# Moving s between partition quadrants with SBUF transfers from SyncE, and turning it on VectorE

**Profiler page.** The page is one execution under the profiler, slowest core; times in us unless marked ns, Lnnn a source line. Parts: engine busy times, 40 slices in busy tenths (PEclk is TensorE's granted clock), DMA queues, the critical chain, the costliest instruction groups (busy, mean ns, idle before and its releaser), DMA issues.

```text
span 312.1 us, 7483 instructions; the slowest of 8 cores (303.5 to 312.1 us)
## 1 busy us (share of the span) xinstructions
PE 262.0 (84%) x3372; PEld 136.7 (44%) x3372; DVE 159.6 (51%) x235; ACT 123.9 (40%) x130; POOL 2.7 (1%) x10
## 2 busy tenths in 40 slices
PE   0365996999999999799998999999999988576660
PEld 0243663645655654557656566345333333222220
DVE  0341762547746746577886678554333314434431
ACT  1035241452444345143432514663475654323321
POOL 1000000000000000000000000000000000000000
PEclk9999997999999999989999999999999999999995
DMA  5999196435854764507437160034499998999996
GB/s 147 315 302 318 45 240 166 135 101 181 262 160 127 259 223 151 170 8 263 144 129 271 43 231 2 2 138 167 167 382 356 351 342 355 361 357 354 355 351 274
DMA packets 22543, 67.92 MB, mean 218 GB/s; under 512 B 1776, under 2 KB 1904, under 8 KB 18416
## 3 DMA queue, kind: packets, MB, share of 16 engines
q1 hardware_dynamic: 22016, 67.12, 63.1%
q10 hardware_dynamic: 496, 0.34, 0.5%
HBM read 33.89 MB, written 33.55 MB: 216 GB/s over the span
## 4 chain that ended last, share of the span: by engine, by line
PE 67%; DMA 20%; DVE 4%; ACT 3%; issue 3%; ACTq 1%; SPq 0%; DVEq 0%
PE gram_ps L302 24%; PE conv_ps L256 19%; DMA out_steps<-out_s 17%; PE out_ps L287 5%; PE conv_ps L277 5%; PE conv_ps L353 4%; PE conv_ps L267 4%; DMA w0T<-w_t 3%; PE out_ps L353 3%; DVE out_s L529 2%; PE inv_ps L322 2%; DVE turned L509 1%; ACT out_s L454 1%; ACT r L426 1%; ACTq L414 1%
## 5 line engine op out<-in xcount | busy, mean ns | idle before, releaser
L302 PE MATMUL gram_ps<-turned 128*64 128x320 f32 x512 | 80.4, 450 | 3.2 <-issue 3.2
L509 DVE STREAM_TRANSPOSE turned<-xs 128x1024 f32<-128x1024 f32 x64 | 75.1, 1216 | 4.4 <-DMA xs<-x_steps 4.3
L256 PE MATMUL conv_ps<-xs,w0T 32*64 32x256 f32 x2048 | 62.4, 385 | 17.2 <-DMA w0T<-w_t 12.6
L256 PEld LDWEIGHTS conv_ps<-xs,w0T 32*64 32x64 f32 x2048 | 47.3, 134 | 28.0 <-issue 21.2
L353 PE MATMUL conv_ps<-s_all,proj 64*128 64x512 f32 x168 | 44.9, 625 | 10.6 <-ACT out_s L454 9.1
L302 PEld LDWEIGHTS gram_ps<-turned 128*64 128x64 f32 x512 | 36.4, 140 | 39.6 <-issue 18.6
L426 ACT ACTIVATE r<-conv_ps,bn_bias,bn_scale 128x1024 f32<-128x1024 f32 x16 | 19.3, 1205 | 77.2 <-PE conv_ps L256 77.2
L454 ACT ACTIVATE out_s<-conv_ps 128x1024 f32<-128x1024 f32 x32 | 32.4, 1022 | 32.8 <-DMA out_steps<-out_s 19.2
L516 DVE TENSOR_TENSOR s_all<-r,o 128x1024 f32<-128x1024 f32 x16 | 19.5, 1219 | 38.2 <-ACT o L440 38.2
L440 ACT ACTIVATE o<-conv_ps,bn_bias,bn_scale 128x1024 f32<-128x1024 f32 x16 | 19.3, 1204 | 41.4 <-PE conv_ps L277 41.4
L520 DVE COPY turned<-out_ps 128x1024 f32<-128x1024 f32 x16 | 19.6, 1225 | 22.5 <-PE out_ps L287 22.5
(11 more groups left out here) (62 smaller groups left out, 100.0 us busy)
## 6 DMA issues: line engine op xcount, KB each, us to landing
xs<-x_steps SPq DMA_DIRECT2D x64, 512.0 KB, 7.1
out_steps<-out_s SPq DMA_DIRECT2D x32, 1024.0 KB, 6.9
w0T<-w_t ACTq DMA_DIRECT2D x4, 64.0 KB, 8.0
w<-w_t ACTq DMA_DIRECT2D x2, 32.0 KB, 7.5
vecs<-vec_cols ACTq DMA_DIRECT2D x1, 7.5 KB, 6.5
```

Source lines behind the costliest of these rows:

```text
L256: mm = nc.tensor.matmul(conv_ps[c * K:(c + 1) * K, i, 0:HALF], w0T[own, k, ct], xs[own, t % X_SLOTS, ct, k, c * HALF:(c + 1) * HALF], star ...
L302: mm = nc.tensor.matmul(gram_ps[c * K:(c + 1) * K, 0:GW], turned[:, t % 2, c * PER_HALF + q, C:GW], turned[:, t % 2, c * PER_HALF + q, :], ...
L509: nc.vector.transpose(turned[:, t % 2, own, 0:C].rearrange("p m (j b) -> p m j b", b=SIDE), xs[:, t % X_SLOTS].rearrange("p ct k (m a) -> ...
```

**Old kernel.**

| what | measured |
|---|---|
| time, median of 2 runs | 312.79 us (311.7 to 313.88) |
| the profiled execution | 313.9 us, its span 312.1 us (slowest core; others from 303.5) |
| TensorE matmul busy | 262.0 us, 84% |
| VectorE busy | 159.6 us, 51% |
| ScalarE busy | 123.9 us, 40% |
| VectorE a turn: x transposes (mean 1216 ns, x4), add (1219), copy of turned s (1225) | 4.86 + 1.22 + 1.23 us |
| VectorE busy in 137 to 166 us / 166 to 195 us (inverse of image 0 beside it) | 23.72 / 20.70 of 29 us |
| DMA from 218 us to the end, in slices of 7.8 us | 382 356 351 342 355 361 357 354 355 351 274 GB/s |
| DMA in the turns (79 to 108 us) | 209 GB/s, DMA engines busy 0.64 |
| chain that ended last | PE 67%, DMA 20%, DVE 4%, ACT 3% |

**Reference program.**

```python
residual = _bn_lrelu(_conv1x1(x, w0, b0), g0, be0, m0, v0)
out = _bn_lrelu(_conv1x1(residual, w1, b1), g1, be1, m1, v1)
out = _bn_lrelu(_conv1x1(out, w2, b2), g2, be2, m2, v2)
sub = out + residual
Vt = sub.reshape(b_, K, hw)                       # K = 64, hw = 16384
Vt = Vt / (L1_EPS + jnp.sum(jnp.abs(Vt), axis=2, keepdims=True))
mat = jnp.einsum('bkn,bjn->bkj', Vt, Vt)
mat_inv = jnp.linalg.inv(mat)
proj = jnp.einsum('bkj,bjn->bkn', mat_inv, Vt)
pf = jnp.einsum('bkn,bcn->bkc', proj, xf)         # xf: x as (b, 256, hw)
out = jnp.einsum('bkn,bkc->bcn', Vt, pf)          # (b, 256, hw)
```

**Modification.** s is laid out differently (image columns by quadrant, not interleaved). A step's s goes by sixteen transfers of 32 partitions x 1 KB, SBUF to SBUF, into `s_quads`, where VectorE turns it with one stream transpose straight into `turned`; the identity matmuls and the copy out of PSUM are gone. The x of a step comes in two loads of 1 MB, not four of 0.5 MB. Each step's Gram product is done in two halves, the second half a turn later than before. The third convolution comes first in a turn, writes to the PSUM banks that held the turned s, and ScalarE puts its result into `s_all`, where the sum is made in place. Ten output groups come ahead of the inverse of image 1, and 19 among its steps.

```diff
-LOADS = 16 * SPACED
-EARLY = 6
+EARLY = 10
+AMID = 19
+    LOADS = 16 * CT
+    MOVES = 16 * QUADS * HALVES * BLOCKS_OF_S
...
             def load_x(t):
                 wait(sp, conv0_done, t - X_SLOTS + 1)
                 wait(sp, xt_ready, PIECES * (t - X_SLOTS + 1))
-                for k in range(SPACED):
-                    spaced_in(t, k).then_inc(x_loaded[t % X_SLOTS], 16)
+                n = t % STEPS // HALVES * QUADS
+                rows = x_steps[t // STEPS, n:n + QUADS].rearrange("s (b k) ct h n -> (s b) k ct h n", k=SPACED)
+                for ct in range(CT):
+                    sp.dma_start(xs[:, t % X_SLOTS, ct], rows[:, :, ct, t % HALVES]
+                                 ).then_inc(x_loaded[t % X_SLOTS], 16)
+
+            def move_s(t):
+                sp.wait_ge(s_ready, t + 1)
+                wait(sp, s_transposed, t - 1)
+                for i in range(QUADS):
+                    for c in range(HALVES):
+                        for k in range(BLOCKS_OF_S):
+                            held = slice(c * K + k * SIDE, c * K + (k + 1) * SIDE)
+                            sp.dma_start(s_quads[i * SIDE:(i + 1) * SIDE, t % 2, c, k],
+                                         s_all[held, t, i * HALF:(i + 1) * HALF]
+                                         ).then_inc(s_placed[t % 2], 16)
...
-            for t in range(1, T):
+            for t in range(1, X_SLOTS):
                 load_x(t)
-            for j in range(STORES):
+            for t in range(T - 1):
+                move_s(t)
+                if t + X_SLOTS < T:
+                    load_x(t + X_SLOTS)
+            store(0)
+            store(1)
+            move_s(T - 1)
+            for j in range(2, STORES):
                 store(j)
...
             for turn in range(T):          # TensorE
+                if last is not None:
+                    conv2(last)
                 conv0(turn)
...
-                if old is not None:
-                    gram_of(old, range(0, 2))
+                if older is not None:
+                    gram_of(older, range(4, 6))
...
-                if last is not None:
-                    conv2(last)
                 conv1(turn)
...
                 if old is not None:
-                    gram_of(old, range(4, 6))
+                    gram_of(old, range(0, 4))
...
-                if last is not None:
-                    turn_s(last)
...
-            def evac_s(t):                 # VectorE
-                dve.wait_ge(s_turned, t + 1)
-                nc.vector.tensor_copy(
-                    turned[:, t % 2, :, C:GW].rearrange("p (c m) k -> p m c k", c=HALVES),
-                    out_ps[:].rearrange("p s (m c k) -> p (s m) c k", c=HALVES, k=K)
-                ).then_inc(s_evac, 1)
+            def turn_s(t):
+                dve.wait_ge(s_placed[t % 2], MOVES * (t // 2 + 1))
+                wait(dve, gram_done, HALVES * (t - 1))
+                nc.vector.transpose(
+                    turned[:, t % 2, :, C:GW].rearrange("p (c m) (k b) -> p m c k b", c=HALVES, b=SIDE),
+                    s_quads[:, t % 2].rearrange("p c k (m a) -> p m c k a", a=SIDE)).then_inc(s_transposed, 1)
```

More of the change, by code:

```diff
@@ L6 @@
 F32 = mybir.dt.float32
-BF16 = mybir.dt.bfloat16
 ACT = mybir.ActivationFunctionType
@@ L61, in projection_kernel @@
     OWN = GROUPS // B
-    INVERSE_TURN = STEPS + 2
+    INVERSE_TURN, INVERSE_PLACE = STEPS + 2, 4
+    BLOCKS_OF_S = K // SIDE
+    LOADS = 16 * CT
+    MOVES = 16 * QUADS * HALVES * BLOCKS_OF_S
     assert J == CT * SPACED
@@ L85, in projection_kernel @@
         turned = sb("turned", [P, 2, CHUNKS, GW])
+        s_quads = sb("s_quads", [P, 2, HALVES, BLOCKS_OF_S, HALF])
         r = sb("r", [P, 2, COLS])
         o1 = sb("o1", [P, COLS])
-        o2 = sb("o2", [P, COLS])
         s_all = sb("s_all", [P, T, COLS])
-        abs_out = sb("abs_out", [P, COLS], BF16)
         l1_parts = sb("l1_parts", [P, T])
@@ L133, in projection_kernel @@
         s_ready = sem("s_ready")
-        s_turned = sem("s_turned")
-        s_evac = sem("s_evac")
+        s_transposed = sem("s_transposed")
+        s_placed = [sem(f"s_placed{i}") for i in range(2)]
         xt_ready = sem("xt_ready")
@@ L164, in inverse_at @@
         def inverse_at(turn, place):
-            n = (turn - INVERSE_TURN) * PER_TURN + place
+            n = (turn - INVERSE_TURN) * PER_TURN + place - INVERSE_PLACE
             return n if 0 <= n < len(INVERSE) else None
@@ L185, in pair_of @@
         def pair_of(n):
-            return (0, 0, 1, 1, 1, 2)[n] if n < EARLY else n % PAIRS
+            return (0, 2, 0)[n] if n < 3 else (n + 1) % PAIRS
         def group_before(n):
             return max((m for m in range(n) if pair_of(m) == pair_of(n)), default=None)
-        assert inverse_at(T - 1, 0) is None
+        assert inverse_at(T - 1, 0) == len(INVERSE) - 1
         @block.sync
@@ L236, in _, with root_rows @@
                                     ).then_inc(root_ready, 1)
-            for b in range(B):
+            def root_rows(b):
                 pool.wait_ge(rows_summed, b + 1)
@@ L240, in _ @@
                                         ).then_inc(rows_rooted, 1)
+            for b in range(B):
+                root_rows(b)
         @block.tensor
@@ L247, in conv0 @@
                 wait(pe, o1_ready, t)
-                wait(pe, o2_ready, t - 1)
                 for k in range(SPACED):
@@ L272, in conv2 @@
                 pe.wait_ge(o1_ready, t + 1)
-                if t + 1 < T:
-                    pe.wait_ge(r_ready, t + 2)
+                wait(pe, o2_ready, t)
+                if t == T - 1:
+                    pe.wait_ge(out_evac["act"], 3)
                 for h, c in ((0, 0), (1, 1), (0, 1), (1, 0)):
                     own = slice(h * K, (h + 1) * K)
-                    mm = nc.tensor.matmul(conv_ps[c * K:(c + 1) * K, 2 + h, :], w12[own, 1],
+                    mm = nc.tensor.matmul(out_ps[c * K:(c + 1) * K, h, :], w12[own, 1],
                                           o1[own, c * CH:(c + 1) * CH], start=True, stop=True)
                 mm.then_inc(conv2_done, 1)
[L281 to L289, removed]
             def gram_of(t, qs):
@@ L293, in gram_of @@
                 if qs[0] == 0:
-                    pe.wait_ge(s_evac, t + 1)
+                    pe.wait_ge(s_transposed, t + 1)
                     pe.wait_ge(xt_ready, PIECES * t + PIECES // 2)
@@ L301, in gram_of @@
                     for c in range(HALVES):
+                        m = c * PER_HALF + q
                         mm = nc.tensor.matmul(gram_ps[c * K:(c + 1) * K, 0:GW],
-                                              turned[:, t % 2, c * PER_HALF + q, C:GW],
-                                              turned[:, t % 2, c * PER_HALF + q, :],
+                                              turned[:, t % 2, m, C:GW], turned[:, t % 2, m, :],
                                               start=(first and q == 0), stop=(last and q == PER_HALF - 1))
-                if qs[-1] == PER_HALF - 1:
+                if qs[-1] in (PER_HALF // 2 - 1, PER_HALF - 1):
                     mm.then_inc(gram_done, 1)
@@ L340, in output @@
                 if j % (HALVES * STEPS) == 0 and ct == 0:
+                    pe.wait_ge(s_ready, STEPS * (b + 1))
                     pe.wait_ge(proj_ready, HALVES * (b + 1))
-                if group_before(n) is None:
-                    pe.wait_ge(*((s_evac, T - 2), (o1_ready, T), (o2_ready, T))[pair_of(n)])
+                if n in (0, 5):
+                    pe.wait_ge(o2_ready, T - 1 + (n == 5))
+                elif n == 1:
+                    pe.wait_ge(r_ready, T)
+                elif n == 3:
+                    pe.wait_ge(o1_ready, T)
                 else:
                     pe.wait_ge(out_evac[taken_by(group_before(n))], taken_until(group_before(n)))
-                if n == EARLY:
-                    pe.wait_ge(s_evac, T)
                 pair = bank_pair(n)
-                by_quad = s_all[:, first:first + HALVES].rearrange("p h (m i a) -> p i h m a", i=QUADS, a=SIDE)
+                by_quad = s_all[:, first:first + HALVES].rearrange("p h (i n) -> p i h n", i=QUADS)
                 for c in range(HALVES):
@@ L359, in _ @@
             for turn in range(T):
-                last, old = step_at(turn, 1), step_at(turn, 2)
+                last, old, older = step_at(turn, 1), step_at(turn, 2), step_at(turn, 3)
                 def place(p):
@@ L364, in place @@
                         inverse(0, inverse_at(turn, p))
+                if last is not None:
+                    conv2(last)
+                place(0)
                 conv0(turn)
-                place(0)
+                place(1)
                 if turn == T - 1:
                     output(0)
-                if old is not None:
-                    gram_of(old, range(0, 2))
-                place(1)
-                if old is not None:
-                    gram_of(old, range(2, 4))
-                place(2)
```

(103 more changed lines are left out.)

**Predicted.** TensorE was taken to bound the turns and stores the end: 312.8 - 11.4 (earlier inverse of image 1) - 2.8 (one more megabyte stored) + 2 (given back) = 300.6; predicted 300.5 us, 293 to 309 in 8 cases of 10.

**After the run.** Change in run time: +11.0%.

| | before | after |
|---|---|---|
| time, median | 314.36 us | 347.55 us |
| ratio after / before | | 1.110, 95% interval 1.104 to 1.116 |
| profiled execution / its span | 313.9 / 312.1 us | 350.3 / 348.5 us |
| TensorE matmul busy | 262.0 us | 278.9 us |
| VectorE busy | 159.6 us | 161.8 us |

A forecast was written before the change was run, and what follows sets the result against it.

The forecast's parts named there:

- TensorE was the pace: In a steady turn TensorE never stops and sets the pace, at 11.15 us a turn before the change.
- the transposing of s: In each turn on TensorE: eight transposes take 1.02 us; removing them saves 16 times 1.02 = 16.3 us.
- VectorE fitted in as said: VectorE's 7.3 us a turn, 8.8 to 9.5 beside the inverse of image 0, still fits into 10.1.
- SyncE's term: SyncE's 16 moves and 2 loads a turn, at 0.35 to 0.5 us each, cost 7 to 9 us, under 10.1.
- The rival: At 854 ns a move issue, SyncE sets the turn at 14.6 us; about 355 us. Slower by over 2%: chance 0.12.
- TensorE's wait on the last step's moves: At the end of the turns, TensorE waits for the final moves of s: about 1.5 us added.
- my sum: Inverse of image 1 begins at about 210 us, 11.4 sooner; whole kernel 312.8 - 11.4 - 2.8 + 2 = 300.6.
- one more megabyte stored: In the store phase: one more megabyte is stored by the start of the inverse of image 1, worth 2.8 us.
- the 512 KB of s a turn fit beside x: In the DMA engines each turn: the 0.5 MB more for s fits beside 2 MB.

**Why the prediction was wrong.**

**The main cause.** The kernel became slower because SyncE can't issue sixteen small transfers and two loads within a turn. One issue of 32 partitions x 1 KB takes 592 ns (median) and about 0.04 us to the next, and the queue runs without a pause: 12.2 us on average for sixteen, and with the loads 13.9 us a turn, where TensorE alone needs 10.3 and the kernel before took 11.15 in an ordinary turn. Runs on the chip show it from three sides. With the same bytes in four transfers the kernel took 315.0 us in place of 347.6. With all sixteen but an eighth of the bytes it took 347.8. With all sixteen, eight issued by GpSimd, it took 331.8, and its fastest core, at full granted clock in its steady turns, had turns of 10.3 us.

**Right: TensorE was the pace, and its work shrank.** I had said that the transposing of s costs 1.02 us of an 11.15 us turn and that without it a turn takes about 10.1. Where the issues are out of the way, the ordinary turn is 10.3 us. VectorE fitted in as said: 7.1 us a turn.

**Wrong: "an estimated 0.35 to 0.5 us each, moves and loads cost 7 to 9 us a turn, still under 10.1".** This step failed: SyncE's term measured 13.9 us a turn. I took the price from stores (332 ns) and x loads (468 ns), though ScalarE's loads onto 32 partitions had at least 466 and a median of 854. The moves took 507 at the least and 592 in the median, the 1 MB loads 630: 11.6 us even with nothing stretched, above the 10.1 to be met. I had also left the gaps out: 18 issues at 0.35 to 0.5 us are 6.3 to 9.0, and with 0.04 us each the upper end is 9.7. A tenth of a microsecond on a price that is paid sixteen times decided the sign. The limit was (10.1 - 1.4) / 16 = 0.54 us for issue and gap; the real value was 0.64, and 0.76 with the stretched ones. What stretches some issues to as much as 2.7 us stays open; it isn't the bytes of s, since they stay with an eighth of them.

The Trainium skill, "DMA: Bandwidth & Descriptors", section "Rules for kernel authors", tells authors to coalesce many small transfers into a large one, since under 64 KB one pays mostly overhead. These were 32 KB each, and the traces agree: 591 ns an issue for 4 KB as 592 for 32 KB, and 652 for 128 KB.

**The rival came true in kind, not in size.** I had named it: SyncE sets the turn if an issue costs 854 ns, with 355 us as the end. It needed only 592, and the end was 347.6. That the two ends are near each other is luck: the rival's own terms, 14 turns at 3.5 us on 312.8, give 362. At a chance of 0.12 for a slower kernel I had rated it too low: the lowest of the four such prices in the profile, 466 ns, was with its gap already near the limit of 0.54 us.

**Missed: the moves also stand in front of the first x load and of the stores.** The x of the fourth turn stood behind the first sixteen moves, and that turn began 10.1 us later than before; the sum had no term for it. For TensorE's wait on the last step's moves I had allowed 1.5 us. Those sixteen moves held SyncE from 233.5 to 245.5 us; TensorE waited 5.3 us and no store was issued. Of the 36.0 us by which the inverse of image 1 began later, 10.1 arose before the fourth turn, 15.3 in the twelve turns to the last turn's first convolution, and 10.7 behind it. With four transfers of an eighth of the bytes this inverse began at 203.5 to 214.7 us by core, around the 210 of my sum.

**Missed: the pause in the stores.** I had counted 2.8 us for one more megabyte stored by the time the inverse of image 1 begins. Four were stored by then and not three, but no time was won: with four transfers of an eighth of the bytes the slowest core took 91.7 us from there to the end, where before it had been 90.7. The change puts ten output groups ahead of this inverse and 19 beside its 27 steps, so its last eight steps run with none (two before), and the stores pause: 7.8 us between two issues on that core, where no gap was over 5.0 before. In the 78 us from 220 us on its DMA engines moved 336 GB/s, against 357 in the 78 us from 225 us before; by my estimate from these rates that is worth some 4 to 5 us. No run changed this order alone, so the pause is seen in every trace of it, but its price isn't tested. (The slices of 342 to 382 GB/s that I had read as beginning at 218 us begin at 226.)

**A second cost, real but smaller.** I had only said that the 512 KB of s a turn fit beside x. They brought the DMA engines from 0.55 to 0.74 busy to 0.78 to 0.96 by core in steady turns, and cost 6.5 us (314.7 against 308.2 us, both with four transfers a step).

**What the 47 us between the predicted 300.5 and the measured 347.6 are.** The issues are 32.5, the bytes 6.5, and 8 remain. To these belong the pause in the stores and some waits for x. I didn't separate them. Single long turns in which TensorE stops without a recorded wait (one of 17.7 us) can't be put down to the change, since the kernel before has one of 16.1 us.

**What to carry to other kernels.**

Count the issues of the queue that will pace them, and price each by the nearest row in shape, taking its whole spread: with a factor of sixteen, 0.1 us is a verdict. A transfer's price to the issuing engine didn't fall with its bytes here, so fewer and larger transfers, or a second issuer that is idle, come before any saving of bytes. The Trainium skill, "DMA: Bandwidth & Descriptors", section "Rules for kernel authors", says of spreading DMAs over engines that it saves only the sequencer's issue time. Here just that was lacking: eight of the sixteen issues given to GpSimd brought 347.6 us to 331.8. And look at what stands behind the new work in the same queue: loads that must be early, and the first stores. When work is moved ahead of a chain of small steps, see that enough is left to fill the chain to its end.

**What the runs showed of the hardware that was not expected.**

- The issue price goes neither by bytes nor by pieces alone. On SyncE a 1 MB store took 332 ns, a 0.5 MB x load 468, a 1 MB x load 630, a 32 KB move within SBUF 592, one of 4 KB 591, and one of 128 KB in four pieces per partition 652. GpSimd took 496 for the 32 KB move.
- Some of SyncE's moves, most often those right behind x loads, took up to 2.7 us to issue, and up to 2.5 us with an eighth of the bytes: it is not the bytes of s. What it is stays open.
- Cores of one run can differ in granted TensorE clock (0.875 to 0.961), and it counts only where TensorE sets the pace: 12.4 against 10.3 us a turn with the issues shared out, and not where SyncE set it (13.5 us a turn on the core at 0.877, 14.1 on the one at 0.930).
- TensorE can stop for 4.3 us in the middle of a product with no wait in the profile, and for 3.2 us in the kernel before. This too is open.
